# A decoder layer: stack rows six partitions apart, loads interleaved with stores, other places for maxima and context statistics

**Profile.** The page is one execution under the profiler, slowest core; times in us unless marked ns, Lnnn a source line. Parts: engine busy times, 40 slices in busy tenths (PEclk is TensorE's granted clock), DMA queues, the critical chain, the costliest instruction groups (busy, mean ns, idle before and its releaser), DMA issues. The chain is left out here.

```text
span 2109.6 us, 29443 instructions
## 1 busy us (share of the span) xinstructions
PE 1842.7 (87%) x11426; PEld 1009.5 (48%) x11426; DVE 1134.6 (54%) x2408; ACT 781.5 (37%) x1210; POOL 391.0 (19%) x404
## 2 busy tenths in 40 slices
PE   3779799889989997999789978997899948999997
PEld 2336235533643364346334633462355335867766
DVE  7626764676568655855685568466844631202111
ACT  1034353435334534453445344534443703031130
POOL 1004001500240034003400240033005010303213
PEclk8679999999999999999999999999999968999999
DMA  7506101700170017002600250034000003523322
GB/s 255 58 12 108 16 2 41 122 3 2 41 123 1 2 54 112 1 1 80 85 2 21 80 65 2 21 83 50 2 11 8 2 14 116 129 92 70 90 55 30
DMA packets 101260, 108.70 MB, mean 52 GB/s; under 512 B 9112, under 2 KB 95970, under 8 KB 101129
## 3 DMA queue, kind: packets, MB, share of 16 engines
q1 hardware_dynamic: 87232, 87.07, 20.5%
q0 software_dynamic: 9984, 12.75, 3.4%
q10 hardware_dynamic: 3920, 7.19, 0.9%
HBM read 70.85 MB, written 38.34 MB: 52 GB/s over the span
## 5 line engine op out<-in xcount | busy, mean ns | idle before, releaser
L613 ACT ACTIVATE pr_x<-psum,key_bias,k_inv 128x512 f32<-128x512 f32 x416 | 299.9, 773 | 344.9 <-PE psum L876 344.9
L1152 DVE TENSOR_TENSOR xn_x<-xn_x,pr_x 128x1024 f32<-128x1024 f32 x240 | 292.2, 1218 | 48.2 <-ACT pr_x L613 45.0
L876 PE MATMUL psum<-qT,xk 64*64 64x512 f32 x2176 | 304.9, 633 | 2.0 <-DVE sumT_x L1157 1.6
L887 PE MATMUL psum<-pr_x,xv 64*64 64x512 f32 x2176 | 292.5, 608 | 0.0
L1027 DVE TENSOR_REDUCE nmax<-psum 128x1 f32<-128x512 f32 (+3 forms) x512 | 222.6, 485 | 116.9 <-PE psum L739 115.4
L597 ACT ACTIVATE pr_s<-psum 128x512 f32<-128x512 f32 x320 | 174.4, 609 | 176.4 <-PE psum L739 99.5
L726 PE MATMUL psum<-k_stack,q_stack 96*128 96x512 bf16 (+3 forms) x512 | 128.8, 333 | 91.9 <-DMA k_stack<-parts 60.4
L491 POOL TENSOR_TENSOR inv_r<-var_r,minus_half 128x4 f32<-128x4 f32 x8 | 8.1, 1007 | 917.4 <-DVE var_r L1002 917.4
L1359 PE MATMUL psum<-w,hT 128*128 128x256 f32 x768 | 166.4, 379 | 0.0
L1347 PE MATMUL psum<-xeT,w 128*128 128x384 f32 x512 | 165.8, 486 | 0.0
L1405 DVE TENSOR_TENSOR oe<-psum,b 128x512 f32<-128x512 f32 x24 | 16.6, 692 | 274.6 <-PE psum L1359 274.6
(11 more groups left out here) (224 smaller groups left out, 2481.4 us busy)
## 6 DMA issues: line engine op xcount, KB each, us to landing
w<-in_L_ffn_w SPq DMA_DIRECT2D x16, 1024.0 KB, 9.8
parts<-pr_s SPq DMA_DIRECT2D x48, 256.0 KB, 2.4
q_stack<-parts SPq DMA_DIRECT2D x48, 256.0 KB, 9.1
k_stack<-parts SPq DMA_DIRECT2D x48, 256.0 KB, 20.6
cb<-in_ctx SPq DMA_DIRECT2D x8, 1152.0 KB
xe<-expert_in SPq DMA_DIRECT2D x8, 792.0 KB, 6.3
expert_in<-xn_x ACTq DMA_DIRECT2D x12, 512.0 KB, 8.3
xn_s<-in_x SPq DMA_DIRECT2D x8, 512.0 KB, 4.8
```

Of the source, the lines that this page charges most:

```text
L613: nc.scalar.activation(pr_x[:, (2 * i + hh) % NPX, :], SX(k - 2 + hh), ACT.Exp, bias=bias, scale=k_inv[:, j * XH + h:j * XH + h + 1]).then ...
L876: mm(dst[to:to + XD, :], xk[lo:lo + XD, hp, j * P + to:j * P + to + XD], qT[lo:lo + XD, hp, :], start=True, stop=True, tile_position=(lo, to),
L887: mm(SUMS[rt][to:to + XD, :], xv[lo:lo + XD, j, 2 * hp + hh, :], pr_x[lo:lo + XD, (2 * i + hh) % NPX, :], start=j == 0, stop=j == KT - 1, ...
L1152: V.tensor_tensor(added, both_heads(i - 1) if j == 1 else added, both_heads(i), ALU.add).then_inc(tiles_added.sem, 1)
```

**Starting point.**

| | before |
|---|---|
| time, median of 3 | 2106.01 us (2100.42 to 2109.14) |
| profiled execution, its time | 2111.36 us |
| its span | 2109.6 us |
| TensorE busy | 1842.7 us (87%) |
| VectorE busy | 1134.6 us |
| ScalarE busy | 781.5 us |
| GpSimd busy | 391.0 us |
| DMA moved | 108.70 MB |
| loads of the parts into the q stack, the k stack, us to landing | 9.1, 20.6 |

**Reference program.**

```python
q = heads(Wq, bq)
k = heads(Wk, bk)
v = heads(Wv, bv)
scores = jnp.einsum('bhqd,bhkd->bhqk', q, k) / SCALE
causal_mask = jnp.arange(seq)[None, :] > jnp.arange(seq)[:, None]
scores = jnp.where(causal_mask, jnp.float32(-1000000000000.0), scores)
probs = jax.nn.softmax(scores, axis=-1)
attn = jnp.einsum('bhqk,bhkd->bhqd', probs, v)
...
x = x + _L0_attn_ref(_layernorm(x, axis=-1), ...)
x = x + _L0_xattn_ref(ctx_768, _layernorm(x, axis=-1), mask_BxS2_bk0, ...)
x = x + _L0_ffn_ref(_layernorm(x, axis=-1), ...)
```

**Patch.** The six rows of a feature (one for each pairing of parts) now lie beside each other, so the 16 features of one part go to partitions j, j+6, j+12 and on, instead of 16 in a row. Each part has its own semaphore for its store, and its loads are issued once that store is done, between the stores of the other parts; before, all six stores were waited for and then all twelve loads issued. In the list of steps the maxima begin at cross step 0 (counting the two steps ahead, behind the third "x_scores") and come two per step, instead of beginning at 3.5 with two and a half per step. The statistics of the context move from 0.3 to 20.9, its normalisation from 20.3 to 25.0, its first key product from 27.2 to 30.5, and the self scores from 22.5 to 22.9.

```diff
--- before.py
+++ after.py
@@ -103,9 +103,9 @@
     return [(name, i) for _, name, i in order if ("s" if name[0] == "s" or name == "load" else "x") in STAGES[kind]]
 
 
-CONTEXT, CONTEXT_FIRST = (0.3, 20.3, 27.2), (-9.0, -6.0, -1.0)
-MAX_AT, MAX_PACE = 3.5, 0.4
-SCORES_AT, SCORES_PACE, SUMS_LAG = 22.5, 0.5, 1.05
+CONTEXT, CONTEXT_FIRST = (20.9, 25.0, 30.5), (-9.0, -6.0, -1.0)
+MAX_AT, MAX_PACE = 0.0, 0.5
+SCORES_AT, SCORES_PACE, SUMS_LAG = 22.9, 0.5, 1.05
 IN_CROSS, HEAD_LAG = 16, 1.3
 OPENING = [("s_load",), ("s_stats",), ("l_stats",), ("c_v", 0), ("c_v", 1), ("c_v", 2), ("c_v", 3), ("s_norm",), ("s_T",),
            ("c_v", 4), ("l_norm",), ("s_q", 0), ("x_base",), ("load",), ("l_T",), ("s_q", 1), ("s_rest", 0), ("l_q",),
@@ -335,7 +335,7 @@
         xs_biased, xx_made = C_("self_bias_added", 1), C_("cross_bias_added", 1)
         rounded = C_("parts_rounded", 4)
         rested = C_("rests_made", 4)
-        stored = C_("parts_stored", 6 * 16)
+        stored = [[C_(f"part_stored_{n}{p}", 16) for p in range(3)] for n in "qk"]
         stacked = C_("parts_stacked", 2 * NPART * 16)
         max_out, max_in = C_("maxima_stored", 16), C_("maxima_placed", 16)
         probs_used = C_("cross_probs_used", 2 * ROW_TILES * NXU, 1)
@@ -410,20 +410,28 @@
                         sp.dma_start(cb[0:left, full, 0:DC], a["ctx_768"][rows(sec.s), full * P:SC, :]
                                      .rearrange("a p d -> (a p) d")).then_inc(c_in.sem, 16)
                     elif name == "s_parts" and i == 1:
-                        for j in range(3):
-                            for qk_ in range(2):
-                                if j < 2:
-                                    sp.wait_ge(rounded.sem, rounded.of(sec.s, 2 * j + qk_ + 1))
-                                else:
-                                    sp.wait_ge(rested.sem, rested.of(sec.s, 2 + qk_ + 1))
-                                sp.dma_start(scratch["parts"][qk_, j, :, :].rearrange("(c p) s -> p c s", p=P),
-                                             part[qk_][:, j, :, :]).then_inc(stored.sem, 16)
-                        sp.wait_ge(stored.sem, stored.of(sec.s, 6 * 16))
-                        for qk_, order in enumerate((Q_PARTS, K_PARTS)):
-                            for j, p in enumerate(order):
-                                sp.dma_start(stack[qk_][j * HS:(j + 1) * HS, :, :],
-                                             scratch["parts"][qk_, p, :, :].rearrange("(h d) s -> d h s", d=HS)
-                                             ).then_inc(stacked.sem, 16)
+                        def store(qk_, p):
+
+                            if p < 2:
+                                sp.wait_ge(rounded.sem, rounded.of(sec.s, 2 * p + qk_ + 1))
+                            else:
+                                sp.wait_ge(rested.sem, rested.of(sec.s, 2 + qk_ + 1))
+                            sp.dma_start(scratch["parts"][qk_, p, :, :].rearrange("(c p) s -> p c s", p=P),
+                                         part[qk_][:, p, :, :]).then_inc(stored[qk_][p].sem, 16)
+
+                        def load(qk_, p):
+
+                            sp.wait_ge(stored[qk_][p].sem, stored[qk_][p].of(sec.s, 16))
+                            for j, part_ in enumerate((Q_PARTS, K_PARTS)[qk_]):
+                                if part_ == p:
+                                    sp.dma_start(stack[qk_][j:MAXROW:NPART, :, :],
+                                                 scratch["parts"][qk_, p, :, :].rearrange("(h d) s -> d h s", d=HS)
+                                                 ).then_inc(stacked.sem, 16)
+
+                        for move, qk_, p in ((store, 0, 0), (store, 1, 0), (store, 0, 1), (load, 0, 0), (store, 1, 1),
+                                             (load, 1, 0), (store, 0, 2), (load, 0, 1), (store, 1, 2), (load, 1, 1),
+                                             (load, 0, 2), (load, 1, 2)):
+                            move(qk_, p)
                     elif name == "s_maxT":
                         sp.wait_ge(g_taken.sem, g_taken.at(sec, TOOK[sec.kind][name, i]))
                         sp.dma_start(scratch["maxima"], nmaxT[:]).then_inc(max_out.sem, 16)
```

**Forecast.** The prediction took TensorE, waiting at "s_max" for both stacks, as the bound where the change acts. From 2106 us it took 58 (wait), 15 (half clock) and 13 (maxima) and added 8 (round trip): 2028 us, range 1998 to 2078.

**After the run.** Run time went down by 5.3%.

| | before | after |
|---|---|---|
| time, median | 2104.85 us (2100.42 to 2109.14) | 1993.32 us (1991.62 to 1995.25) |
| ratio to before, 95% interval | | 0.9471 (0.9448 to 0.9493) |
| span of the profiled execution | 2109.6 us | 1990.9 us |
| TensorE busy | 1842.7 us | 1818.3 us |
| TensorE idle (span less busy) | 266.9 us | 172.6 us |

A forecast was written before the change was run, and what follows sets the result against it.

The forecast's parts named there:

- The wait for the stacks: TensorE at "s_max" until both stacks land: loads spread six partitions apart run near 261 GB/s, the wait goes, about -58 us.
- the forecast's path to the other side: Loads gain nothing from the spread, land near 834; TensorE idles 5 us more per section, about 2146 us; chance of slower 0.05.
- The half clock: Cross sums after the stacks' wait took 1.93 us against 1.04; with maxima, 2.2 us in each of seven sections, -15 us.
- The waits for maxima: TensorE's waits for VectorE's maxima: two per step instead of two and three in turn, perhaps -13 of 26.5 us.
- The context's statistics: VectorE's statistics of the context move to where it has slack; no term in the sum.
- The round trip of the maxima: Fewer transposes of the context to hide the maxima's round trip behind: +1 us in each section, +8 us.

**Why the prediction was wrong.**

The forecast was 2028 us, with a range of 1998 to 2078; the kernel took 1993.32. The direction and the main mechanism were right. The step that failed was the context's work: moving it was counted as nothing, and it was worth 48 us. Two terms of the sum were also too small.

**The main cause of the outcome.** Before, TensorE stood 8.5 us in each of seven sections (59.5 us) ahead of the first score products for the row maxima (the first maxima), until the two stacks had come back from DRAM, and then ran for some microseconds at the half clock. The change brings the stacks in earlier by two means. With the rows of a part six partitions apart and nothing else changed, the loads moved 209 GB/s instead of 111, and the kernel took 2041.67 us, 62 less than the kernel before in the same runs. With the loads interleaved with the stores and nothing else changed, it took 2046.26 us, 53 less. With the rows two apart instead of six it took 2041.29, so the width of the spread is not what counts. Rows apart and interleaving together, at the old places of the maxima and of the context's work, took 2040.62. So the two do not add: each removes the same wait. The new places are the second gain, 47 us more (2040.62 to 1993.32), and they need the faster loads: with the new places and interleaved loads but neighbouring rows the kernel took 2050.50 us, no better than the 2046.26 without the new places, because there TensorE comes to the first maxima sooner and again waits for the stacks, 42.7 us over the run.

**The wait for the stacks: -58 us forecast; 60.4 us in the waits, right.** It was argued that a load into 16 neighbouring partitions was slow and that one spread over 96 would move about 261 GB/s, so that the stacks would land about 23 us after the first store. In the kernel after stores and loads together moved 255 to 270 GB/s and all traffic was over within some 24 us of the first store. For the loads alone 261 was too high: with the rows apart and nothing else changed they moved 209. That the spread would gain nothing, the loads land as late as before and the kernel take 2146 us was the forecast's path to the other side. The kernel that has all of the change but the spread took 2050.50 us, 53 less than the kernel before and not 40 more. That path took the rate of 111 GB/s as fixed and gave nothing for loading earlier. With the interleaved issue the first load starts 6.8 us after the first store instead of 13.6, neighbouring rows were loaded at 127 to 152 GB/s once the stores were over, and the stacks were there 33.9 us after the first store instead of 44.1.

**The half clock: -15 us forecast; 24.4 us measured, the term too small.** Only the slow stretch behind the wait for the stacks had been counted, 2.2 us in each of seven sections, and that part was about right: with the rows apart and nothing else changed TensorE's busy time fell by 16.6 us. In the kernel after it fell by 24.4 us at the same number of instructions, so 7.8 came with the other changes. The trace of the kernel before shows a second dip that was not counted, after the sums of the exponentials in the middle of the maxima: there the cross scores took 1.99 us instead of 1.09 and the sums 1.25 instead of 1.04. With the rows apart alone the dip is still there (1.99 and 1.51 us); in the kernel after both take their 1.09 and 1.04 at that place. This gain needs the context's new places too: with the context's work alone put back, the busy time is only 2.9 us below that of the kernel before.

**The waits for maxima: -13 us forecast; 23.9 us measured, the term too small.** It was set at half of the 26.5 us without a row that said so. With two maxima behind each cross step VectorE needs about the 2.6 us that TensorE needs, and the wait falls to 2.6 us over the whole run. When maxima and scores alone were put back to their old places, the kernel took 2020.11 us with 26.3 us of these waits: 27 us more than the kernel after for this part of the change, twice the forecast.

**The context's statistics: said to move to where VectorE has slack, and given no term.** That was the step that failed: the sum had 0 for it. With the context's work (statistics, normalisation, first key product) alone put back to its old places, the kernel took 2041.69 us, 48 more (43 by the ratios to the kernel before that was timed beside each). Between the two profiled executions TensorE's waits for maxima account for 18.1 us of it, its waits for the context's copies for 14.0, and its longer busy time for 21.5; the round trip of the maxima gives 6.1 back.

Before the change the statistics cost little at their place. VectorE did them in the cross steps ahead of the first maxima, was done with them at 826.2 us, 0.6 behind the moment at which TensorE had come to the maxima, and then stood idle itself until the stacks were there:

```profile
826.07 0.17 DVE L1002 TENSOR_SCALAR var_c<-mv_c 128x13 f32<-128x13 f32 x1
826.15 1.22 DVE L1152 TENSOR_TENSOR xn_x<-xn_x,pr_x 128x1024 f32<-128x1024 f32 x1
835.68 1.40 DVE L1027 TENSOR_REDUCE nmax<-psum 128x1 f32<-128x512 f32 x3 [8.31 <-PE psum L739]
```

The change begins the maxima three cross steps earlier, in just these steps. Left there, the statistics fall between the first maxima, in a stretch in which VectorE has no gap. The normalisation was not free even before: TensorE's transposes of the context waited 18.3 us for VectorE's copies, and 6.3 us of such waits are left in the kernel after, a gain that the forecast did not have either.

The two places depend on each other. From the kernel with both at the old places (2040.62), moving the context alone gained about 20 us (2020.11), and moving both gained 47. Moving the maxima alone gave 2041.69: 1 us more by the medians, 8 less by the ratios, so nothing clear.

**The round trip of the maxima: +8 us forecast; 6.2 us measured, the size about right.** TensorE's waits for the maxima on their way through DRAM grew from 4.4 to 10.6 us. They came in four more places, and not as 1 us in every section.

The sum of the rows closes: -60.4 for the stacks, -23.9 for maxima, -12.0 for the context's copies, +6.2 for the round trip are -90.1 of the 94.3 us of idle time, and 24.4 of clock, together 114.5 of the 118.7 us between the two profiled spans.

**What stays open.** The part of a section ahead of the first store is 47.1 us in the kernel before and 48.8 in the one after, in the sections shown; no run isolates that. Nor is it shown why the loads of neighbouring rows moved 127 to 152 GB/s behind interleaved stores and 111 when issued in a row, or which part of the context's work cost how much. No run has the new places without any change to the DMA.

**What to carry to other kernels.**

When a load runs at a full share of the DMA engines and at half or less of the rate of another one with pieces of the same size, look at the partitions it goes to, and try them further apart (two and six were tried here): one slice in the program was worth 62 us. Starting the loads between the stores was worth 53 us by itself and almost nothing on top. When work is pulled forward in time, list what the other engines already do in the stretch it lands in; that has to be moved before the gain counts in full (48 us here hung on that). And put a price on each item that a change moves, even where it goes to an idle engine: the term of 0 was the dearest mistake of this forecast.

**What the runs showed of the hardware.**

Loads of 16 rows each, issued in a row and at a full share of the DMA engines, moved 111 GB/s into neighbours, 229 into every second and 209 into every sixth partition.

The Trainium skill, SBUF — State Buffer, section "Door 1: The DMA port swizzle", maps partitions to 16 ports, puts partitions 0 to 15 on 4 of them with about 109 GB/s and a range of 8 ports at about 218. The first of these agrees with the 111 of this trace. By its map, rows two apart reach 8 ports, two rows to a port, and its figure of 218 is near the measured 229. Rows six apart reach 13 or 14 ports by the same map, which by the number of ports alone, at the page's 27.2 GB/s for each, would allow an estimated 354 GB/s or more; the measured 209 says otherwise. What agrees with all three is the number of rows on the fullest port by that map, 4, 2 and 2, though only these three layouts were tried.

Sixteen neighbouring rows were not bound to 111 GB/s: with loads issued between the stores, the loads that were left behind the last store moved 152 GB/s with the new places and 127 with the old ones, at a share of 1.08 and 1.14.

The granted clock of TensorE fell to 0.51 (1.2 GHz for most of that window) behind an idle stretch of 9.3 us (832 to 840 us, the kernel before). It also fell behind four waits of 0.39, 0.16, 0.51 and 1.57 us within 6 us (the kernel after with the context's work at its old places): the clock of the window from 802 to 806 us was 0.57, and the cross sums took 1.95 us instead of 1.04. Behind a single wait of 1.10 us (the kernel after with all stores first) the cross sums kept 1.04, and behind one of 2.00 us (the kernel before with the interleaved issue alone) the clock of the window from 801 to 806 us was 1.00. These are single places in the traces; no run varied the waits alone.
